# Cross-attention, first and last head: context wait moved behind the second head's scores, other orders of products, mask loaded by ScalarE's queue

**Profiler page.** How to read it: one execution, slowest core, us unless ns; L and a number is a source line. 1 busy time by engine, 2 the same in 40 slices (tenths; PEclk the granted TensorE clock), 3 DMA queues, 4 the chain that set the end, 5 groups by cost and what they waited for, 6 DMA issues and landing times.

```text
span 634.5 us, 9374 instructions
## 1 busy us (share of the span) xinstructions
PE 619.7 (98%) x3218; PEld 505.4 (80%) x3218; DVE 515.5 (81%) x732; ACT 423.7 (67%) x555; POOL 20.6 (3%) x31
## 2 busy tenths in 40 slices
PE   8899999999999999999999999999999999999997
PEld 7789999998876788888888888676656788888886
DVE  5756676565688899999999997788776899999996
ACT  4735544546574788888888886456464778878774
POOL 2000000003600000000000000000001000000000
PEclk9989999999999999999999999999999999999999
DMA  8552222201934599999999999675643899999990
GB/s 328 231 249 83 83 83 83 75 7 43 381 112 171 216 350 363 352 349 360 353 351 354 359 352 347 259 269 190 212 166 130 303 355 359 367 353 378 352 364 29
DMA packets 26341, 160.52 MB, mean 253 GB/s; under 512 B 3024, under 2 KB 3152, under 8 KB 10448
## 3 DMA queue, kind: packets, MB, share of 16 engines
q1 hardware_dynamic: 26320, 160.24, 67.8%
HBM read 159.97 MB, written 0.26 MB: 253 GB/s over the span
## 4 chain that ended last, share of the span: by engine, by line
PE 88%; DVE 6%; ACT 3%; issue 2%; DMA 1%; SPq 0%; DVEq 0%; ACTq 0%
PE PS L440 23%; PE PS L442 23%; PE PS L441 22%; PE PS L882 3%; PE PS L780 2%; PE PS L526 2%; PE PS L819 2%; PE PS L461 2%; DMA cT<-in_ctxT 1%; DVE ring_low L1396 1%; PE PS L728 1%; PE PS L953 1%; PE PS L855 1%; ACT high L1009 1%; PE PS L543 1%
## 5 line engine op out<-in xcount | busy, mean ns | idle before, releaser
L1396 DVE TENSOR_TENSOR ring_low<-ring,high 128x2048 fp32r<-128x2048 f32 (+1 forms) x139 | 279.8, 2014 | 3.2 <-ACT high L1009 3.1
L1009 ACT CAST high<-ring 128x2048 fp32r<-128x2048 f32 (+1 forms) x137 | 232.7, 1702 | 12.4 <-PE PS L442 5.5
L440 PE MATMUL PS<-high,nTl 128*128 128x512 f32 x304 | 125.9, 414 | 0.4 <-DVE ring_low L1396 0.4
L442 PE MATMUL PS<-ring_low,nTh 128*128 128x512 f32 x304 | 119.3, 392 | 0.0
L441 PE MATMUL PS<-high,nTh 128*128 128x512 f32 x304 | 118.8, 391 | 0.0
L440 PE MATMUL PS<-high,hTl 128*128 128x512 f32 x182 | 71.1, 390 | 0.0
L442 PE MATMUL PS<-ring_low,hTh 128*128 128x512 f32 x182 | 71.0, 390 | 0.0
L441 PE MATMUL PS<-high,hTh 128*128 128x512 f32 x182 | 70.8, 389 | 0.0
L442 PEld LDWEIGHTS PS<-ring_low,nTh 128*128 128x128 f32 x304 | 57.0, 188 | 12.8
L440 PEld LDWEIGHTS PS<-high,nTl 128*128 128x128 f32 x304 | 57.2, 188 | 10.9 <-issue 0.6
L441 PEld LDWEIGHTS PS<-high,nTh 128*128 128x128 f32 x304 | 57.4, 189 | 10.5 <-issue 0.5
(11 more groups left out here) (274 smaller groups left out, 1016.7 us busy)
## 6 DMA issues: line engine op xcount, KB each, us to landing
ring<-in_w SPq DMA_DIRECT2D x64, 1024.0 KB, 4.8
ring<-in_gu SPq DMA_DIRECT2D x33, 1024.0 KB, 6.9
ring<-in_dn SPq DMA_DIRECT2D x33, 512.0 KB, 6.8
ring<-in_wq SPq DMA_DIRECT2D x8, 1024.0 KB, 4.9
ring<-in_wo SPq DMA_DIRECT2D x8, 1024.0 KB, 4.8
qk_sb<-in_qk SPq DMA_DIRECT2D x8, 640.0 KB, 3.9
vo_sb<-in_vo SPq DMA_DIRECT2D x8, 640.0 KB, 3.9
ring<-in_in_w SPq DMA_DIRECT2D x4, 1024.0 KB, 8.9
```

Source lines behind the costliest of these rows:

```text
L440: mm(dst, sl, mh, start=start, stop=False, **kw)
L442: return mm(dst, sh, ml, start=False, stop=stop, **kw)
L1009: nc.scalar.copy(high[:, c % HIGHS, 0:n], ring[:, c % SLOTS, 0:n]).then_inc(hi_ready, 1)
L1396: return V.tensor_tensor(dst, src, hi.bitcast(F32), ALU.subtract)
```

**Timings so far.**

| | before |
|---|---|
| time, median of 3 runs | 637.34 us (637.17 to 637.55) |
| the profiled execution: its time | 636.23 us |
| the profiled execution: its span | 634.5 us |
| busy: TensorE, weight load, VectorE, ScalarE, GpSimd | 98%, 80%, 81%, 67%, 3% |
| chain of work that ended last | TensorE 88%, VectorE 6%, ScalarE 3%, issue 2%, DMA 1% |
| longest single waits of TensorE in the first 60 us | 2.0 us (line 440, for `cxl`), 1.6 us (line 461, for `ident`) |
| HBM | 159.97 MB read, 253 GB/s over the span |

**Reference program.**

```python
x = x + xattn(layernorm(x), ctx_1024, mask, Wq, Wk, Wv, Wo)

# xattn: 2 batches x 64 text rows, 1024 context rows of 256, 16 query heads in 8 groups, head size 128
q = (text_hidden @ Wq).reshape(B, T_text, 16, 128).transpose(0, 2, 1, 3)
k = jnp.repeat((vision_tokens @ Wk).reshape(B, T_vis, 8, 128).transpose(0, 2, 1, 3), 2, axis=1)
v = jnp.repeat((vision_tokens @ Wv).reshape(B, T_vis, 8, 128).transpose(0, 2, 1, 3), 2, axis=1)
scores = jnp.einsum('bhtd,bhsd->bhts', q, k) / scale
scores = jnp.where(vision_mask[:, None, None, :], scores, -jnp.inf)
attn = jnp.nan_to_num(jax.nn.softmax(scores, axis=-1), nan=0.0)
out = jnp.einsum('bhts,bhsd->bhtd', attn, v)
return out.transpose(0, 2, 1, 3).reshape(B, T_text, 2048) @ Wo
```

**Patch.** Six edits, all in cross-attention. TensorE's wait for the low part of the context (`LO["cx"]`, 3) goes from ahead of head 1 into `x_head`, behind the scores. VectorE takes the low part of head 0's transposed weights of batch 1 ahead of `x_co(0, 0)`, and `x_co(0, 1)` ahead of the two `cx_low(0, ...)`. The first score tile does the four products with the high part of the query first and the two with its low part last. The last head's value and output products are also ordered so that those without the latest low part come first, and the value product goes to PSUM bank 1. The mask is loaded by a DMA that ScalarE issues as its first instruction and not by the fifth of the sync engine's.

```diff
         x_qp = PS[:, 2, :]
         x_tr = [PS[:, 5, :], PS[:, 6, :]]
         x_ma, x_mb = PS[:, 7, 0:256], PS[:, 7, 256:512]
+        x_last = PS[:, 1, 0:256]
 
 
         L = {n: sem("ld_" + n) for n in ("x", "qk", "vo", "mask", "cT0", "cT0b", "cT1", "cx0", "cx1", "vec", "row", "rope", "out")}
...
             load(qk_sb[:], qk[0], L["qk"])
             for n in range(2):
                 load(cT[:, 0, :, n * 512:(n + 1) * 512], ctxT[:, 0, :, n * 512:(n + 1) * 512], L["cT0" if n == 0 else "cT0b"])
-            load(mask8[:].rearrange("p b s -> p (b s)"), mask.to_broadcast([P, B * S2]), L["mask"])
             load(cT[:, 1], ctxT[:, 1], L["cT1"])
             load(cx[:, 0], ctx[:, 0], L["cx0"])
 
...
                            q_sb[:].rearrange("p (h b q) -> p b h q", b=B, h=2), start=True, stop=True)
                 i.then_inc(qp_ready, 1)
 
-            def x_score(j, b):
-                for n in range(2):
+            def x_score(j, b, tiles=range(2)):
+                for n in tiles:
                     if isinstance(j, int) and j == 0:
                         pe.wait_ge(LO["cT"], b * 2 + n + 1)
                     for kc in range(KC):
...
                             [a[:, kc].rearrange("p b (h q) -> p h b q", h=2) for a in (coTh, coTl)], start=(kc == 0), stop=(kc == KC - 1))
                 i.then_inc(oT_ready, 1)
 
-            def x_out(j, last=False):
+            def x_out(j):
                 pe.wait_ge(oT_copied, j + 1)
                 for h in range(2):
                     w = slice(KC * P + h * D, KC * P + (h + 1) * D)
                     i = mm3(ACC, (oTh[:, h, :], oTl[:, h, :]), (voh[:, w], vol[:, w]), start=False,
-                            stop=last and h == 1, skip_group_check=True)
+                            stop=False, skip_group_check=True)
                 i.then_inc(wo_done, 1)
 
             def x_head(j, nxt):
...
                 x_out(j - 1)
                 if nxt:
                     x_qT(j + 1)
+                    pe.wait_ge(LO["cx"], 3)
                 x_mix(j, 0, 0)
                 x_probT(j, 1)
                 x_mix(j, 0, 1)
...
             keep_warm(3, PS[:, 5, :])
             x_qproj_full(0)
             mm(ACC, ident[:], xt[:], start=True, stop=False, skip_group_check=True)
+            pe.wait_ge(H["qp"], 1)
+            pe.wait_ge(LO["cT"], 1)
+            part = x_scores[0][:, 0:512]
+            for kc in range(KC):
+                mm(part, qph[:, kc, 0, :], cTh[:, 0, kc, 0:512], start=(kc == 0), stop=False)
+                mm(part, qph[:, kc, 0, :], cTl[:, 0, kc, 0:512], start=False, stop=False)
             pe.wait_ge(qp_copied, 1)
-            x_score(0, 0)
+            for kc in range(KC):
+                mm(part, qpl[:, kc, 0, :], cTh[:, 0, kc, 0:512], start=False, stop=(kc == KC - 1))
+            x_score(0, 0, [1])
             x_score(0, 1)
             x_probT(0, 0)
             x_q_full(1)
...
             x_mix(0, 1, 0)
             x_mix(0, 1, 1)
             x_coT(0, 0)
-            pe.wait_ge(LO["cx"], 3)
             with pe.Fori(1, XKV - 1) as j:
                 x_head(j, True)
             x_head(XKV - 1, False)
...
             pe.wait_ge(coT_copied, XKV * 2 - 1)
             x_coT(XKV - 1, 1)
             keep_warm(4, PS[:, 5, :])
-            x_value(XKV - 1)
+            pe.wait_ge(LO["vo"], XKV)
+            pe.wait_ge(H["coT"], 2 * XKV)
+            v = [(voh[:, kc * P:(kc + 1) * P], vol[:, kc * P:(kc + 1) * P]) for kc in range(KC)]
+            c = [[a[:, kc].rearrange("p b (h q) -> p h b q", h=2) for a in (coTh, coTl)] for kc in range(KC)]
+            dst = x_last.rearrange("p (h b q) -> p h b q", h=2, b=B)
+            for kc in range(KC):
+                mm(dst, v[kc][1], c[kc][0], start=(kc == 0), stop=False)
+                mm(dst, v[kc][0], c[kc][0], start=False, stop=False)
+            pe.wait_ge(coT_copied, 2 * XKV)
+            for kc in range(KC):
+                i = mm(dst, v[kc][0], c[kc][1], start=False, stop=(kc == KC - 1))
+            i.then_inc(oT_ready, 1)
             keep_warm(4, PS[:, 5, :])
-            x_out(XKV - 1, last=True)
+            w = [slice(KC * P + h * D, KC * P + (h + 1) * D) for h in range(2)]
+            pe.wait_ge(H["oT"], XKV)
+            for h in range(2):
+                mm(ACC, oTh[:, h, :], voh[:, w[h]], start=False, stop=False, skip_group_check=True)
+                mm(ACC, oTh[:, h, :], vol[:, w[h]], start=False, stop=False, skip_group_check=True)
+            pe.wait_ge(oT_copied, XKV)
+            for h in range(2):
+                i = mm(ACC, oTl[:, h, :], voh[:, w[h]], start=False, stop=(h == 1), skip_group_check=True)
+            i.then_inc(wo_done, 1)
 
 
             keep_warm(12, PS[:, 1, :])
...
                 act.wait_ge(coT_ready, j * 2 + b + 1)
                 nc.scalar.copy(coTh[:, :, b, :], (x_mb if b else x_ma).rearrange("p (k q) -> p k q", k=KC)).then_inc(H["coT"], 1)
 
-            def x_oT_high(j):
+            def x_oT_high(j, src=x_ma):
                 act.wait_ge(oT_ready, j + 1)
-                nc.scalar.copy(oTh[:].rearrange("p h t -> p (h t)"), x_ma).then_inc(H["oT"], 1)
+                nc.scalar.copy(oTh[:].rearrange("p h t -> p (h t)"), src).then_inc(H["oT"], 1)
 
             def x_exp(j, b):
                 act.wait_ge(nb_ready, j * 2 + b + 1)
...
                     nc.scalar.copy(qph[:].rearrange("p a b q -> p (a b q)"), x_qp).then_inc(H["qp"], 1)
 
 
+            act.dma_start(mask8[:].rearrange("p b s -> p (b s)"), mask.to_broadcast([P, B * S2])).then_inc(L["mask"], 16)
             nc.scalar.preload_act_table_set("natural_log_exp_and_others")
             act.wait_ge(s_pool, 7)
             root(1, rs[:, 0:1], moments[:, 1:2], bias=epsc[:, 1:2])
...
             in_high(3)
             x_coT_high(XKV - 1, 1)
             in_high(4)
-            x_oT_high(XKV - 1)
+            x_oT_high(XKV - 1, x_last)
             in_high(5)
             in_high(6)
 
...
                 low(coTl[:, :, b, :], (x_mb if b else x_ma).rearrange("p (k q) -> p k q", k=KC),
                     coTh[:, :, b, :]).then_inc(coT_copied, 1)
 
-            def x_oT(j):
+            def x_oT(j, src=x_ma):
                 dve.wait_ge(H["oT"], j + 1)
-                low(oTl[:].rearrange("p h t -> p (h t)"), x_ma, oTh[:].rearrange("p h t -> p (h t)")).then_inc(oT_copied, 1)
+                low(oTl[:].rearrange("p h t -> p (h t)"), src, oTh[:].rearrange("p h t -> p (h t)")).then_inc(oT_copied, 1)
 
             def qk_low(j):
                 dve.wait_ge(H["qk"], j - 1)
...
             cx_low(1, 0, 1).then_inc(LO["cx"], 1)
             cx_low(1, 1, 2).then_inc(LO["cx"], 1)
             x_recip(0, 1)
+            x_pT(0, 1)
             x_co(0, 0)
-            x_pT(0, 1)
             x_qp_(1)
             vo_low(0)
+            x_co(0, 1)
             cx_low(0, 0, 3)
             cx_low(0, 1, 4).then_inc(LO["cx"], 1)
-            x_co(0, 1)
             x_coT(0, 0)
             with dve.Fori(1, XKV - 1) as j:
                 x_head(j, True)
             x_head(XKV - 1, False)
             x_coT(XKV - 1, 1)
-            x_oT(XKV - 1)
+            x_oT(XKV - 1, x_last)
 
 
             dve.wait_ge(wo_done, XKV)
```

**Estimate beforehand.** TensorE's own work was taken to set the end, so only its waits and clock could be won: 2.04 + 1.6 - 0.6 + 0.46 + 0.4 = 3.9 us less, giving 633.5 us, range 632.3 to 635.7.

**After the run.** The kernel needs nearly the same time, 0.24% less.

The changed kernel takes 634.9 us (median of 12 executions, 633.5 to 636.4); the kernel before, timed again beside it, takes 636.49 us (12 executions, 635.1 to 637.6). The ratio is 0.9976, 95% interval 0.9965 to 0.9986: about 1.5 us less, where 3.9 us had been forecast. The time lies in the forecast range (632.3 to 635.7 us), and by luck: the median of the kernel before is 0.85 us lower in these 12 executions than in the first three, and 0.9976 of the first 637.34 us would be 635.8 us. The profiled execution of the changed kernel took 633.88 us, its span is 632.1 us.

The account below looks back on a forecast made before the run.

Parts of the forecast that it names:

- TensorE's wait for the context's low part ahead of head 1 goes: Ahead of head 1: moving the wait behind the scores saves 2.04 us, of which about 0.6 us returns waiting for VectorE.
- The clock's loss behind that wait: Right behind the wait ahead of head 1: granted clock 0.91 over 18.0 us loses 1.6 us, which goes with the wait.
- The first head neither gains nor loses: First head: nothing expected, as VectorE's low parts before the first maximum hang on a context load with unchanged queued bytes.
- The rival named ahead: Start and head 1: mask's load delays x and projections, clock falls twice, 2 to 3 us return: 637.5 us; slower 0.03.
- VectorE's order takes away the 0.46 us ahead of the mix: Ahead of the mix: the reorder on VectorE was to remove a wait of 0.46 us.
- The last head gains 0.4 us: Last head: four of six output products move ahead of a wait; value and output together were estimated at 0.4 us.

**Why the forecast of 3.9 us came out at 1.5 us.**

The change was forecast to save 3.9 us and saved about 1.5 us (634.9 against 636.49 us, ratio 0.9976). **The main cause of the outcome: around head 1 and in the last head the change gains 2.9 us, and the mask's load, moved to the front of ScalarE's queue, takes back 1.5 us of it by the ratios (0.9976, and 0.9953 with the load alone put back) and 2.3 us by the medians (634.9 and 632.61 us).** The gain is 2.9 and not 3.9 us mainly because the fall of the clock that it was to remove came in only five of the 15 executions of the kernel before. With the load alone moved the kernel before gets 2.0 to 2.4 us slower, ratio 1.0037.

The time lies in the forecast range partly by luck, as the kernel before was faster beside it than when the forecast was made (636.49 and 637.34 us).

The profiles, one execution each, show where the difference lies. A full clock means here that the mean granted clock of the execution is 0.999 or 1.000. Times in us; the third column runs from the start of the first exponential to the last head's second pair of transposes, the fourth from there to the transposes of the next normalization, the fifth from there to the end.

| kernel | first exponential starts | to the last head's transposes | to the next transposes | to the end |
|---|---|---|---|---|
| before (clock 0.50 for some 3 us) | 16.91 | 142.31 | 7.40 | 467.88 |
| before, mask's load alone moved (full clock) | 19.19 | 140.78 | 7.41 | 467.82 |
| before, wait alone moved (full clock) | 18.24 | 138.71 | 7.40 | 467.85 |
| changed (full clock) | 18.47 | 138.99 | 6.80 | 467.84 |
| changed, mask's load put back (full clock) | 17.68 | 138.83 | 6.80 | 467.89 |

- *TensorE's wait for the context's low part ahead of head 1 goes (2.04 us), and 0.6 us come back as a wait for VectorE.* Right. In the changed kernel scores follow on the transposes directly, and the new wait is 0.66 us, for the low part of batch 0's result. The table has 140.78 - 138.71 = 2.07 us for the wait, both at a full clock.
- *The clock's loss behind that wait, 1.6 us, goes as well.* The step is right, but as a term of the median it was mis-sized. The profile of the kernel before shows the granted clock at 0.50, the 1.2 GHz level, from 33 to 36 us, and the table 142.31 - 140.78 = 1.5 us for it. But one profile is one execution: with the mask's load alone moved, the same 2.0 us of waiting was followed by a clock of 1.00. Of 15 executions of the kernel before, five had a mean clock of 0.996 or 0.997 and a median of 637.02 us, ten 0.999 or 1.000 and 635.26 us, so the term is worth 1.8 us in a third of the executions and nothing in the others. In 13 more it was nine of them. With the wait moved and nothing else all six took 633.3 to 633.9 us at a full clock. The Trainium skill, "TensorE: Matmul & The Clock Gate", in the section "What's actually happening", says of the warm-up that the clock's activity window isn't started with the kernel, so that the same kernel has more or fewer slow products from run to run. The traces agree that the same kernel differs from run to run, here in the middle of it.
- *The first head neither gains nor loses, as the queued bytes stay the same.* This is the step that failed. The bytes are the same, but the mask is one row of 2 KB read 128 times, and while it is loaded the core's DMA moves 170 GB/s and not 360. In its old place this fell at 7 to 9 us (193 GB/s), behind x; at the front it falls on x, which lands at 6.07 and not 3.61 us, and on what follows it: the context's first quarter can be used from 9.07 us (6.55 to 8.43 us in four profiles with the mask in its old place). The first exponential starts at 18.47 us, in those four between 16.91 and 18.24 us. With the wait for x filled with products, so that the clock stayed full, the kernel took 633.65 us, 1.0 us more than with the load put back (632.61 us): that is the price of the late start. With a plain load of the same size in that place x landed at 4.27 us and nothing measurable was lost (632.73 us): it is what is loaded, not the second queue.
- *The rival named ahead: the mask's load competes with x, the projections slip, and the clock falls in the gap and again before head 1, 637.5 us.* Its mechanism was right for x and the projections, and its size too large. TensorE stands idle for 2.02 us at 6.2 us; with eight more warming products there the spread of the run times went from 2.9 to 0.4 us, x being as late as before. The changed kernel's mean clock was 0.997 in six of its twelve executions (634.7 to 635.5 us) and 0.999 or 1.000 in the other six; the three shortest of all (633.5 to 634.0 us) had 0.999. With the products none of six executions had less than 0.999. The clock doesn't explain all of it: the longest one (636.4 us) had 1.000. No profile caught the fall behind this wait, so where it lies stays inferred here; it was seen behind one of 2.73 us, with the mask loaded once x had landed: 0.50 at 16 to 18 us. Ahead of head 1 the wait is gone, and the profile shows a full clock there.
- *VectorE's order takes away the 0.46 us ahead of the mix.* The wait isn't in the changed kernel's trace, but nothing is gained by it: from the first exponential to the last head's transposes are 138.71 us with the wait alone moved, where the 0.46 us are still there and the new wait of 0.66 us is not, and 138.99 and 138.83 us with VectorE's order too. The time passes into the wait behind head 1's scores, where VectorE ends last.
- *The last head gains 0.4 us.* It gains 0.6 us (6.80 and not 7.40 us in the table).

The sum without the mask: 2.04 - 0.66 + 0.46 + 0.59 = 2.4 us from the traces. With the mask's load put back the kernel took 632.61 us, 2.65 us under the executions of the kernel before with a full clock (635.26 us) and 4.4 us under those with the fall (637.02 us). So the forecast of 3.9 us lies between the two, and what it left out is the mask.

**What to carry to other kernels.**

Which transfer sits beside the first one that everything waits for counts more than the bytes in the queue: a load that reads one row for all partitions is slow for its size, so it belongs behind the loads that the chain hangs on and ahead of its own first use, and both ends have to be looked at: at the front it cost 1.5 to 2.3 us here, and issued once x had landed it came too late and cost TensorE a wait of 2.73 us in the profile. A clock that falls behind a wait of some 2 us in one profile is a chance, not a whole term of the sum: look at the run times and mean clocks of all executions first. Where such a wait can't be removed, cheap products in it made the time steady here (spread 0.4 and not 2.9 us). And a wait that goes is a gain only if no other comes in its place: the 0.46 us here passed into the next wait for the same engine.

**What the runs showed of the hardware that was not expected.**

- A 256 KB load whose source is one row of 2 KB takes the core's DMA down to 170 GB/s over 2 to 5 us; a load of 128 different rows of 2 KB in the same place leaves it at 362 GB/s. The Trainium skill, "DMA: Bandwidth & Descriptors", in the section "Queues, rings and completion order", says that each DMA engine goes round the queues that have work, one packet of each at a time. The trace fits: x, on the other queue, slowed down with the mask (6.07 and not 3.61 us). That the repeated row makes the load slow is the nearest reading, but no run changes it alone.
- The granted clock can fall to 0.50 behind waits of TensorE of 2.04 and 2.73 us, and stayed at 1.00 behind ones of 2.0, 1.9 and 2.02 us. Run times spread by about 2 us or more in all four kernels with such a wait (the kernel before, the changed one, the mask moved alone and the mask issued late), and by 0.4 to 0.7 us in all four without one. Of the 58 timed executions of the first four whose clock is on record 26 had a mean clock of 0.994 to 0.997; of the 22 of the others none was under 0.999.
- The landing times of one load order vary: the context's first quarter could be used from 6.55 us in the kernel before, from 7.94 us with the wait alone moved, and from 8.43 us with the mask put back, though the loads ahead of it are the same.
